# Local attention with three chunks in work at once and two buffers for the normalised input

### Which function is being tuned?

```python
xn = _ln(xf, norm1_g, norm1_b)                     # over the channels
qkv = (xw @ qkv_w.T + qkv_b).reshape(-1, N, 3, NH, hd).transpose(2, 0, 3, 1, 4)
q, k, v = (qkv[0] * SCALE, qkv[1], qkv[2])
attn = jnp.einsum('whnd,whmd->whnm', q, k)
attn = jax.nn.softmax(attn + bias[None], axis=-1)
out = jnp.einsum('whnm,whmd->whnd', attn, v)
img = conv9x9(v as an image) + gaze_b              # depthwise, out + img go on
```

### Which lines change?

The list of each engine is regrouped into steps. Step m holds the attention of chunk m - 1, the projections of chunk m, and the statistics of chunk m + 1. A first step has no attention (`attend=False`), step 15 has no statistics (`normalise=False`), and `last_chunk` is the attention of chunk 15 alone. `xn` gets a second buffer, since `affine` of chunk m + 1 writes while the projections of chunk m may still read.

- TensorE: two scores, mean, two scores, both halves of Q, two turns, variance, two weighs, a turn, the first half of K, a turn, the second half of K, two weighs, V. Q's first half goes to bank `pj[1]` and its second to `pj[0]`; K, which went to the banks `tp`, goes to `pj[0]` and `pj[1]`; these two banks also take mean, variance and V, so each has its own waits for the copy that frees it.
- ScalarE: the query copy stands before the fourth exponential, the root between the second and third copy of turned probabilities, the key copy before the fourth, `affine` behind the output copies.
- VectorE: `scale` is split into `invert` (the reciprocal) and `scale`; the query copy stands before the fourth denominators, the key copy between `invert` and `scale`, V at the end.
- GpSimd: unchanged. SyncE: the store is moved into a function of its own; what is issued and waited for, and in which order, is unchanged.

The diff, cut to its core (blank lines left out, and in the second part the removed lines too):

```diff
-        xn = sb("xn", [P, KT, CHUNK])
+        xn = sb("xn", [P, 2, KT, CHUNK])
...
+            def project(k, bank, col):
+                for kt in range(KT):
+                    last = nc.tensor.matmul(bank[:], qkvw_sb[:, kt, col:col + P], xn[:, k, kt],
+                                            start=kt == 0, stop=kt == KT - 1)
+                last.then_inc(projected, 1)
+            def project_values(k, h):
+                for p in range(2):
+                    t = (2 * h + p) * P
                     for kt in range(KT):
+                        last = nc.tensor.matmul(pj[h][:, p * C:(p + 1) * C], xn[:, k, kt, t:t + P],
+                                                qkvw_sb[:, kt, 2 * C:3 * C], start=kt == 0, stop=kt == KT - 1)
+                last.then_inc(projected, 1)
...
-            def chunk(n, k, following):
+            def step(m, j, k, attend=True, normalise=True):
+                n = m - 1
+                if attend:
+                    for ct in range(KT):
+                        pe.wait_ge(q_ready[ct], m)
+                        pe.wait_ge(k_ready[ct], m)
+                    scores(n, 0)
+                    scores(n, 1)
+                if normalise:
+                    if attend:
+                        pe.wait_ge(vt_ready, 2 * m + 1)
+                    else:
+                        pe.wait_ge(centered, 2)
+                    mean(j + k, 1 - k)
+                if attend:
+                    scores(n, 2)
+                    scores(n, 3)
+                pe.wait_ge(xn_ready, m + 2)
+                if attend:
+                    pe.wait_ge(vt_ready, 2 * m + 2)
+                else:
+                    pe.wait_ge(std_done, 1)
+                project(k, pj[1], 0)
+                if normalise:
+                    pe.wait_ge(centered, m + 3)
+                project(k, pj[0], P)
+                if attend:
+                    turn(n, 0)
+                    turn(n, 1)
+                pe.wait_ge(q_ready[0], m + 1)
+                if normalise:
+                    variance(m + 1)
+                if attend:
+                    weigh(n, 1 - k, 0)
+                    weigh(n, 1 - k, 1)
+                    turn(n, 2)
+                pe.wait_ge(q_ready[1], m + 1)
+                project(k, pj[0], C)
+                if attend:
+                    turn(n, 3)
+                if normalise:
+                    pe.wait_ge(std_done, m + 2)
+                project(k, pj[1], C + P)
+                if attend:
+                    weigh(n, 1 - k, 2)
+                    weigh(n, 1 - k, 3)
+                for h in range(2):
+                    pe.wait_ge(k_ready[h], m + 1)
+                    project_values(k, h)
+            def last_chunk(n):
                 for ct in range(KT):
                     pe.wait_ge(q_ready[ct], n + 1)
                     pe.wait_ge(k_ready[ct], n + 1)
-                scores(n, 0)
-                scores(n, 1)
-                pe.wait_ge(vt_ready, n * 2 + 4)
-                if following is not None:
-                    mean(following, 1 - k)
-                scores(n, 2)
-                scores(n, 3)
-                if following is not None:
-                    variance(n + 1)
+                for p in range(PAIRS):
+                    scores(n, p)
+                pe.wait_ge(vt_ready, 2 * n + 4)
                 turn(n, 0)
                 turn(n, 1)
-                weigh(n, k, 0)
+                weigh(n, n % 2, 0)
                 turn(n, 2)
-                weigh(n, k, 1)
+                weigh(n, n % 2, 1)
                 turn(n, 3)
-                weigh(n, k, 2)
-                weigh(n, k, 3)
-                if following is not None:
-                    qkv(n + 1)
+                weigh(n, n % 2, 2)
+                weigh(n, n % 2, 3)
             pe.wait_ge(weights_landed, 16 * LOADS)
             pe.wait_ge(setup_done, 3)
             mean(0, 0)
             variance(0)
-            qkv(0)
+            step(0, 0, 0, attend=False)
             with pe.Fori(0, TILES // 2 - 1) as j:
-                chunk(2 * j, 0, j)
-                chunk(2 * j + 1, 1, j + 1)
-            chunk(TILES - 2, 0, TILES // 2 - 1)
-            chunk(TILES - 1, 1, None)
+                step(2 * j + 1, j, 1)
+                step(2 * j + 2, j + 1, 0)
+            step(TILES - 1, TILES // 2 - 1, 1, normalise=False)
+            last_chunk(TILES - 1)
...
-            def affine(n):
+            def affine(n, k):
                 act.wait_ge(scaled, n + 2)
                 for kt in range(KT):
-                    last = nc.scalar.activation(win(xn[:, kt]), xh[:, kt].rearrange("p (r c s) -> p r c s", r=WS, s=WS),
+                    last = nc.scalar.activation(win(xn[:, k, kt]), xh[:, kt].rearrange("p (r c s) -> p r c s", r=WS, s=WS),
                                                 ACT.Identity, scale=v("norm1_g", kt), bias=v("norm1_b", kt))
                 last.then_inc(xn_ready, 1)
-            def queries_keys(n):
+            def queries(n):
                 act.wait_ge(projected, n * SLOTS + 1)
                 for r in range(4):
                     rows = slice(32 * r, 32 * r + 32)
-                    last = nc.scalar.activation(qm_head(rows, 0, r), pj[0][rows, :].rearrange(
+                    last = nc.scalar.activation(qm_head(rows, 0, r), pj[1][rows, :].rearrange(
                         "p (c t) -> p c t", c=WS), ACT.Identity, scale=SCALE, bias=qb4[rows, 0:1])
                 last.then_inc(q_ready[0], 1)
+            def keys(n):
                 act.wait_ge(projected, n * SLOTS + 3)
-                nc.scalar.activation(k_sb[:, 0], tp[0][:], ACT.Identity, bias=v("qkv_b", 2)).then_inc(k_ready[0], 1)
+                nc.scalar.activation(k_sb[:, 0], pj[0][:], ACT.Identity, bias=v("qkv_b", 2)).then_inc(k_ready[0], 1)
...
-            def chunk(n, j, k, following):
-                exponent(n, 0)
-                exponent(n, 1)
-                if following:
-                    square(n + 1)
-                exponent(n, 2)
-                copy_turned(n, 0)
-                exponent(n, 3)
-                if following:
-                    deviation(n + 1)
-                copy_turned(n, 1)
-                copy_turned(n, 2)
-                copy_turned(n, 3)
-                if following:
-                    affine(n + 1)
-                outputs(n, j, k)
-                if following:
-                    queries_keys(n + 1)
+            def step(m, j, k, attend=True, normalise=True):
+                n = m - 1
+                if attend:
+                    exponent(n, 0)
+                    exponent(n, 1)
+                if normalise:
+                    square(m + 1)
+                if attend:
+                    exponent(n, 2)
+                queries(m)
+                if attend:
+                    exponent(n, 3)
+                    copy_turned(n, 0)
+                    copy_turned(n, 1)
+                if normalise:
+                    deviation(m + 1)
+                if attend:
+                    copy_turned(n, 2)
+                keys(m)
+                if attend:
+                    copy_turned(n, 3)
+                    outputs(n, j, k)
+                if normalise:
+                    affine(m + 1, k)
             act.wait_ge(weights_landed, 16 * LOADS)
             act.wait_ge(setup_done, 3)
             square(0)
             deviation(0)
-            affine(0)
-            queries_keys(0)
+            affine(0, 0)
+            step(0, 0, 1, attend=False)
             with act.Fori(0, TILES // 2 - 1) as j:
-                for k in range(2):
-                    chunk(2 * j + k, j, k, True)
-            chunk(TILES - 2, TILES // 2 - 1, 0, True)
-            chunk(TILES - 1, TILES // 2 - 1, 1, False)
+                step(2 * j + 1, j, 0)
+                step(2 * j + 2, j, 1)
+            step(TILES - 1, TILES // 2 - 1, 0, normalise=False)
+            for p in range(PAIRS):
+                exponent(TILES - 1, p)
+                if p >= 2:
+                    copy_turned(TILES - 1, p - 2)
+            copy_turned(TILES - 1, 2)
+            copy_turned(TILES - 1, 3)
+            outputs(TILES - 1, TILES // 2 - 1, 1)
...
+            def invert(n):
                 dve.wait_ge(std_done, n + 1)
                 nc.vector.reciprocal(rstd[:], std[:]).then_inc(rstd_done, 1)
+            def scale(n):
                 dve.wait_ge(rstd_done, n + 1)
                 dve.wait_ge(xn_ready, n + 1)
                 for kt in range(KT):
                     last = nc.vector.tensor_tensor(xh[:, kt], xc[:, kt], rstd[:], ALU.mult)
                 last.then_inc(scaled, 1)
-            def queries_keys_values(n, j, k):
+            def queries(n):
                 dve.wait_ge(projected, n * SLOTS + 2)
                 for r in range(4):
                     rows = slice(32 * r, 32 * r + 32)
-                    last = nc.vector.tensor_scalar(qm_head(rows, 1, r), pj[1][rows, :].rearrange(
```

(89 more changed lines are left out.)

### What did one profiled run look like?

One profiled execution on the slowest core, in us unless ns is written; L12 is line 12 of the kernel. 1 busy time (PEld: TensorE's weight loads), 2 busy tenths in 40 slices (PEclk: granted clock), 3 DMA queues, 4 the chain that ended last, 5 costly groups with the idle time before them and its releaser, 6 DMA issues. The chain is left out here.

```text
span 3742.0 us, 86492 instructions
## 1 busy us (share of the span) xinstructions
PE 3472.4 (93%) x31168; PEld 2194.7 (59%) x31168; DVE 2271.1 (61%) x2919; ACT 1773.6 (47%) x3080; POOL 2130.6 (57%) x2383
## 2 busy tenths in 40 slices
PE   7999999999997999999999996888886688899999
PEld 4566666666664566666666664555555688344444
DVE  6988878788866788878788864565551004222221
ACT  6555555555557555555555553444442220333332
POOL 5799999999995899999999992222221000000000
PEclk9999999999999999999999997888887899999999
DMA  2000000000001000000000005111116995000010
GB/s 68 2 12 6 11 6 11 6 6 11 6 13 41 2 12 6 11 6 11 6 6 11 6 13 105 45 44 48 49 40 141 213 203 155 28 22 34 34 34 17
DMA packets 251318, 140.08 MB, mean 37 GB/s; under 512 B 206016, under 2 KB 225088, under 8 KB 250176
## 3 DMA queue, kind: packets, MB, share of 16 engines
q1 hardware_dynamic: 244448, 112.66, 12.9%
q10 hardware_dynamic: 6752, 25.91, 2.8%
HBM read 104.97 MB, written 33.55 MB: 37 GB/s over the span
## 5 line engine op out<-in xcount | busy, mean ns | idle before, releaser
L430 POOL TENSOR_TENSOR p_low<-probs 128x384 bf16<-128x384 f32 x2048 | 1864.9, 933 | 199.4 <-ACT probs L340 116.1
L340 ACT ACTIVATE probs<-sT 128x512 f32<-128x512 f32 x2048 | 1112.0, 595 | 900.4 <-PE sT L197 899.6
L487 DVE TENSOR_REDUCE chunk_max<-s_max 128x1 f32<-128x1024 f32 x960 | 1173.9, 1223 | 377.1 <-PE s_max L187 371.2
L210 PE MATMUL acc<-g_sb,probs 128*128 128x129 bf16 x8192 | 861.8, 221 | 5.0 <-POOL p_low L430 4.4
L212 PE MATMUL acc<-g_sb,p_low 128*128 128x65 bf16 x8192 | 832.4, 193 | 0.0
L210 PEld LDWEIGHTS acc<-g_sb,probs 128*128 128x128 bf16 x8192 | 738.9, 98 | 131.9 <-POOL p_low L430 13.3
L212 PEld LDWEIGHTS acc<-g_sb,p_low 128*128 128x128 bf16 x8192 | 728.7, 98 | 120.4 <-issue 0.6
L196 PE MATMUL sT<-q,kh 128*128 (+1 forms) x2048 | 779.1, 380 | 0.0
L197 PE MATMUL sT<-q,kl 128*128 (+1 forms) x2048 | 777.4, 380 | 0.0
L187 PE MATMUL s_max<-kh,q 128*128 128x512 bf16 x1920 | 575.1, 381 | 7.0 <-DVE chunk_max L487 6.8
L493 DVE TENSOR_TENSOR p_low<-probs 128x256 bf16<-128x256 f32 x1024 | 526.4, 514 | 61.9 <-ACT probs L340 61.7
(11 more groups left out here) (109 smaller groups left out, 3065.1 us busy)
## 6 DMA issues: line engine op xcount, KB each, us to landing
band<-in_taps SPq DMA_DIRECT2D x128, 320.0 KB, 5.8
conv_v_sb<-v_scratch ACTq DMA_DIRECT2D x16, 1024.0 KB, 17.8
x_ring<-in_x SPq DMA_DIRECT2D x16, 512.0 KB, 3.7
x_res<-in_x SPq DMA_DIRECT2D x32, 256.0 KB, 2.8
x_scratch<-y SPq DMA_DIRECT2D x32, 256.0 KB, 2.2
window_x_in<-x_scratch SPq DMA_DIRECT2D x16, 512.0 KB, 3.7
v_scratch<-window_vt SPq DMA_DIRECT2D x512, 16.0 KB
o_scratch<-window_o_sb ACTq DMA_DIRECT2D x16, 512.0 KB, 2.9
```

The source lines that it names most:

```text
L210: nc.tensor.matmul(out, p_high[:, u % 4, cols], g_sb[:, 2 * u + k, :], start=u == 0 and k == 0 and t % 2 == 0, stop=False, skip_group_chec ...
L340: nc.scalar.activation(probs[:, u % 4, k * GROUP:(k + 1) * GROUP], sT[:, SCORE_BANK[j]], ACT.Exp).then_inc(exped, 1)
L430: last = nc.gpsimd.tensor_tensor(p_low[:, u % 4, cols], probs[:, u % 4, cols], p_high[:, u % 4, cols], ALU.subtract)
L487: nc.vector.tensor_reduce(chunk_max[:, p:p + 1], s_max[:].rearrange("p h n -> p (h n)"), X, ALU.max).then_inc(pair_free, 1)
```

### How fast was the old version?

| | us |
|---|---|
| Runs | 3745.77, 3747.07, 3751.76; median 3747.07 |
| Profiled execution | 3743.8, its span 3742.0 |
| Busy in the span: TensorE, VectorE, ScalarE, GpSimd | 3472.4, 2271.1, 1773.6, 2130.6 |
| `window_part`: first instruction of its queue to the first of the next stage | 2266.93 to 2838.79 |

### What was predicted before the run?

A chain through the normalised input bound the kernel; SyncE's stores would next. Stage 532.2 to 417.9 us, less 3.8 for the opening, gains 110.5 from 3743.8; adding 3.3 for the median gives 3636 us, range 3620 to 3682.

### What happened to the run time?

New time over old: 0.9746, so faster.

The changed kernel takes 3653.25 us (median of four runs, 3650.63 to 3657.04), where the kernel before took 3748.51 beside it: ratio 0.9746, interval 0.9729 to 0.9763. It is 95 us faster; 110 were forecast. The profiled execution took 3657.04 us, its span is 3655.2.

What follows compares the result with a forecast made beforehand.

Steps and rivals of the forecast that it cites:

- What bounds it: Attention stage before the change: a chain repeating every 34.07 us, no engine filling it, TensorE idle 3.12 us before Q.
- SyncE becomes the bound: SyncE's queue after the change: 27.4 us per looped store, above TensorE's 25.2 us step, so SyncE sets the pace.
- some 2 us before each mean: TensorE stops some 2 us before each mean, waiting for the load of x queued behind a store.
- TensorE's step of 25.2 us: TensorE's regrouped list walked at full clock: 8.8 us to the last scores' end, then 16.4 us.
- The sum: Attention stage from first store to end of last: 417.9 us, where it was 532.2 us.
- SyncE's slack: At SyncE's wait for V: 1.6 us of lateness costs nothing, half of what exceeds it does.
- The last step: Step 15 on TensorE: lacks mean and variance, 3.5 us, so the last V is ready at 396.7 us.
- The opening: First step, with variance and two waits between Q and K: first store 3.8 us later, bounds 0 and 8.
- The rival of the clock: TensorE at half clock 10 us in each step: 30.2 us per step, gain 55 us, 3692 us; chance 0.13.
- The in-order rival: A wrongly placed wait in one engine's queue: 5 us delay gives 29 us per step, 3675 us; chance 0.10.
- SyncE is no bound: Fourth rival, in the attention stage: steps of 25.2 us throughout, gain 133 us, 3614 us; chance 0.04.
- The second buffer: Buffer for the normalised input: without it, affine would have to wait for V1; no separate size given.

Runs made afterwards that it cites:

- the kernel with the stop alone: Changed kernel with SyncE's loop written out and each load of x issued behind the first DMA of a store of V: 3662.05 us, ratio 0.9767.

### Why was the prediction right, and where it was off?

- *What bounds it; SyncE becomes the bound.* Right, shown by the two kernels with the loop written out: nothing before the change, 39 us after it. The loads come behind the stores as reckoned, and the stops (1.15 to 2.68 us) are the "some 2 us before each mean", though they stand before seven of the fourteen means and not before each.
- *TensorE's step of 25.2 us.* Right: 25.28 where nothing stops it. The parts that I had walked (0.25 us idle before variance, the query copy ahead of the fourth exponential, keys before V) are in the trace as written.
- *The sum.* This is where a term was mis-sized. I let a stop cost only its length, took that as covered by SyncE's slack, and kept the clock at 2.4 GHz. From the first store to the end of the last the sum gave 417.9 us, the profile 435.65, that is 2672.75 + 73.59 - 2310.69. The 17.8 us, piece by piece: the six looped stores of the first batch end at 169.1 instead of 163.3 (5.8, the wait for V at 2453.53, behind the fall of 14 us); V of chunk 8 comes at 226.1 instead of 215.0 (5.3 more, behind the fall of 10 us); the second batch's looped stores add 1.3; the end, with the last step below, 5.4. Removing the stops gave 413.9.
- *The last step.* I gave step 15 21.7 us, since it lacks mean and variance. It took 24.7, from one copy of V to the next: TensorE waits 1.57 us at the first weigh, and the first half of K runs at half clock for the most part. I put the wait down to the missing variance, which in the other steps covers the chain from the query copy over the fourth exponential to the copy of turned probabilities; no run tests that.

```profile
2712.68 1.02 PE L835 MATMUL window_ob<-window_attT,window_vt 64*32 64x64 f32 x64 [1.57 <-ACT window_attT L958]
...
2714.52 3.18 PE L793 MATMUL window_pj<-window_xn,window_qkvw_sb 128*128 128x512 f32 x4
```

- *The opening.* 3.8 us were reckoned; measured from the queue's first DMA, the first store is at 40.65 us against 37.72, 2.9 later.
- *The rival of the clock.* I had written that it holds through every step for 10 us (0.13) or not at all. It was a mixture: falls with the stops, and none from turns and weighs once the stops were gone. My argument against it looked for an empty microsecond among turns and weighs, and passed over the one that my own sum had put in, the 2 us before each mean. The rule of the Trainium skill ("TensorE: Matmul & The Clock Gate", "A second HAM failure mode: psum-queue depth-cycling"), that short idle gaps between groups of matmuls can make the clock oscillate, agrees with the trace of the kernel with the stop alone: its clock went to 0.50 and back at six of fourteen stops, and this cost 20 us of work beside 22 us of standing still. I had weighed the rule too lightly.
- *The in-order rival* and *SyncE is no bound*: neither came, but the fourth became true once the loop was written out, at the 3614 us that it named.
- *The second buffer.* Of it I had written that without it affine would have to wait for V1. It does (2.08 us), and that costs nothing; I had not asked who was waiting behind it.

The forecast of 3636 us was 17 too low, and most of the difference is what the rival of the clock had named, in part of the steps; the rest is the last step's wait. That the time still fell into the range is owed to its width: no term of the sum held a fall of the clock behind a stop.

### What carries over to other kernels?

When an overlap shortens a period, reckon every queue that had time to spare before, the DMA issuer among them: here SyncE's stores were worth nothing at 34 us per chunk and set the pace at 27. A load that stands in a queue behind a long batch of stores is late by the whole batch; move it ahead of the batch, or make the batch cheaper to issue (constant addresses took a quarter off). And don't price a stop of TensorE at its length, which here was about half of its cost: look at the granted clock behind it, and remove the stop, or put even useless work in its place.

### What did the runs show of the hardware?

- DMAs issued from SyncE in a loop, their addresses from the loop's counter, follow each other every 0.82 us, of which the DMA itself takes 0.62; with constant addresses they follow every 0.61 us (loop written out) to 0.66 (the stores behind the loop).
- A stop of TensorE as short as 1.15 us came with a fall of the granted clock to 1.2 GHz, while one of 2.11 us did not. Falls lasted from 3 to 14 us, also while TensorE was fully busy. Which stops come with a fall, and for how long, differs between executions of the same kernel; what decides it these runs leave open.
